# Redundant semaphore waits taken out of a six-layer local-attention kernel on eight cores

### What is the reference?

```python
h = layernorm(x) * (1 + ca) + sa                      # x: 2048 tokens x 128
x = x + ga * causal_attention(h, Wq, Wk, Wv)          # 8 blocks of 256, softmax over the whole block
h = layernorm(x) * (1 + cb) + sb
x = x + gb * six_layers(h)

for i in range(6):                                    # six_layers, on sequences of 256 tokens
    s = shift_tokens(x)                               # half of the channels one token back
    q, k, v = split(s @ Wqkv[i])                      # 16 heads of 64
    q, k = l2norm(q) * q_scale[i], l2norm(k) * k_scale[i]
    q, k = rotary(q), rotary(k)                       # with a scale by position
    x = x + local_attention(q, k, v) @ Wo[i]          # windows of 32, each sees itself and the one before
    xn = layernorm(shift_tokens(x)) * g + b
    a, gate = split(xn @ W1[i] + b1)
    x = x + (a * gelu(gate)) @ W2[i] + b2             # inner width 341
```

### Which lines change?

Calls of `need` and `wait_ge` are taken out where another wait, on the same engine earlier or on the same stage, already implies them. By count these are 191 waiting-only instructions on TensorE, 11 on ScalarE and 77 on VectorE. Some waits become conditional (only at the first tile of a layer, or only for certain tiles); in `scores` the order of the waits is another; for tile 12 on VectorE two parts of `hidden_gated` change places; GpSimd's `scaled_tables` waits for one name in place of four. The arithmetic and everything else in the order of the stages is the same. The core of the diff:

```diff
@@ -756,7 +760,8 @@
 
             def projected(e, part, h, o, c=0):
 
-                pe.wait_ge(s_wqk, 16 * (layer(e) + 1))
+                if opens(e):
+                    pe.wait_ge(s_wqk, 16 * (layer(e) + 1))
                 w = 2048 * slot(e) + 1024 * part + 512 * h
                 return mm(o, tokens_in(e, 0)[:, c:], wqk[:, w:w + 512], start=True, stop=True)
 
...
@@ -764,17 +769,14 @@
 
                 if layer(e) == 0:
                     pe.wait_ge(*((a_xa, 1), (v_edge, 1), (a_xa, 3), (a_xa, 3))[tile(e)])
-                need(pe, "v_xa", tile_in(e))
 
             def queries(e, h):
                 if full(e):
                     arrived(e)
                     if h == 0:
                         need(pe, "v_ms0" if full(e - 1) else "v_ms1", e - 1)
-                    if h == 1:
+                    if h == 1 and not full(e - 1):
                         need(pe, "v_xa", e - 3)
-                        need(pe, "v_qq1", e - 1)
-                        need(pe, "a_sqq1", e - 1)
                     if not packed(e):
                         projected(e, 0, h, pq[h]).then_inc(S["t_pq%d" % h], 1)
                     elif h == 0:
...
@@ -786,10 +788,10 @@
                 if live(e):
                     arrived(e)
                     if h == 0:
+                        need(pe, "v_xa", tile_in(e))
+                    if h == 0 and not full(e - 1):
                         need(pe, "a_KT0", e - 1)
                     if h == 1:
-                        need(pe, "v_kk1", e - 1)
-                        need(pe, "a_sqk1", e - 1)
                         need(pe, "a_y1", e - 2)
                     projected(e, 1, h, pk[h]).then_inc(S["t_pk%d" % h], 1)
 
...
@@ -813,24 +815,13 @@
             def keys_by_channel(e, h):
                 if live(e):
                     need(pe, "g_kn%d" % h, e)
-                    if h == 0:
-                        need(pe, "a_xnT", e - 2)
-                        need(pe, "a_pT0", e - 1)
-                        need(pe, "v_kk0", e)
-                        need(pe, "a_sqk0", e)
-                    if h == 1:
-                        need(pe, "v_h0", e - 2)
-                        need(pe, "v_h1", e - 2)
+                    if h == 1 and e == E - 1:
                         need(pe, "v_h2", e - 2)
-                        need(pe, "a_y0", e - 1)
                     transposed(trk[h], half_of(kc, e, h)).then_inc(S["t_trk%d" % h], 1)
 
             def queries_by_channel(e, h):
                 if full(e):
                     need(pe, "g_qn%d" % h, e)
-                    if h == 0:
-                        need(pe, "v_lnx", e - 2)
-                        need(pe, "a_QT0", e - 1)
                     if h == 1:
                         need(pe, "a_xw", e)
                     if not (packed(e) and h):
...
@@ -839,9 +830,8 @@
             def scores(e, h):
 
                 if full(e):
+                    need(pe, "a_KT%d" % h, e)
                     mask_written(pe, e, h)
-                    need(pe, "a_QT%d" % (0 if packed(e) else h), e)
-                    need(pe, "a_KT%d" % h, e)
                     Q3 = half_of(QT, e, h).rearrange("p (a m) -> p a m", a=PR // 2)
                     K3 = kept(tile(e), h)
                     b = blocks(e)
...
@@ -860,11 +850,8 @@
                 if full(e):
                     need(pe, "g_pn%d" % h, e)
                     if h == 0:
-                        need(pe, "a_KT0", e)
                         need(pe, "v_kk0", e + 1)
-                        need(pe, "a_sqk0", e + 1)
                     if h == 1:
-                        need(pe, "v_lnx", e - 1)
                         need(pe, "a_QT0", e + 1)
                     transposed(prt[h], half_of(pr, e, h), PR // 4 * len(blocks(e))).then_inc(S["t_pT%d" % h], 1)
 
@@ -872,15 +859,10 @@
 
                 if full(e):
                     need(pe, "a_pT%d" % h, e)
-                    need(pe, "a_xw", e)
-                    if h == 0:
-                        need(pe, "a_KT1", e)
+                    if h == 0 and e >= 15:
                         need(pe, "a_QT1", e)
                     if h == 1:
-                        need(pe, "a_pT1", e)
                         need(pe, "v_kk1", e + 1)
-                        need(pe, "a_sqk1", e + 1)
-                        need(pe, "a_y1", e - 1)
 
                     n = PR // 4 * len(blocks(e))
                     for par in range(2):
...
@@ -945,15 +916,12 @@
             def gate(e):
                 if full(e):
                     need(pe, "a_xnT", e)
+                    if opens(e) or not full(e - 1):
+                        pe.wait_ge(s_w1, 16 * (layer(e) + 1))
                     hidden(e, 1, hgp, "t_hg")
 
             def up(e):
                 if full(e):
-                    need(pe, "v_h0", e - 1)
-                    need(pe, "v_h1", e - 1)
-                    need(pe, "v_h2", e - 1)
-                    need(pe, "a_KT1", e + 1)
-                    need(pe, "a_y0", e + 1)
                     hidden(e, 0, hap, "t_ha")
 
             def down(e, j):
@@ -961,10 +929,8 @@
                 if full(e):
                     need(pe, "v_h%d" % j, e)
                     if j == 0:
-                        pe.wait_ge(s_w2, 48 * (layer(e) + 1))
-                        need(pe, "v_xa", e - 1)
-                        need(pe, "v_qq1", e + 2)
-                        need(pe, "a_sqq1", e + 2)
+                        if opens(e) or not full(e - 1):
+                            pe.wait_ge(s_w2, 48 * (layer(e) + 1))
                     c = low(e)
                     k0, kn = FCH[j]
                     o = (slot(e) * 3 + j) * P
...
                     need(act, "t_pk%d" % h, e)
-                    need(act, "v_ssk%d" % h, e - 1)
                     A(half_of(sqk, 0, h), pk[h], ACT.Square).then_inc(S["a_sqk%d" % h], 1)
 
             def window_tokens(e):
...
@@ -1849,9 +1799,8 @@
             def rotary_queries(e, h):
                 if full(e) and not (packed(e) and h):
                     need(dve, "a_sqq%d" % h, e)
-                    need(dve, "g_tab", e)
-                    need(dve, "t_trq%d" % h, e - len(qc))
-                    need(dve, "g_qr%d" % h, e - 1)
+                    if e == 0:
+                        need(dve, "g_tab", e)
                     V.tensor_tensor(heads(half_of(qc, e, h)), heads(pq[h]), table(e, 0), ALU.mult)
                     V.tensor_tensor(heads(half_of(qsn, 0, h)), rot(pq[h]), table(e, 1), ALU.mult)\
                         .then_inc(S["v_qq%d" % h], 1)
...
@@ -1883,16 +1829,14 @@
             def guarded_norms(e):
 
                 if live(e):
-                    for name in ("v_ssq0", "v_ssq1", "v_ssk0", "v_ssk1", "v_rs"):
-                        need(dve, name, e - (name == "v_rs"))
+                    for name in ("v_ssq1", "v_ssk1"):
+                        need(dve, name, e)
                     V.tensor_reduce(nq_g, pairs, AX.X, ALU.max).then_inc(S["v_nx"], 1)
 
             def inverse_norms(e):
 
                 if live(e):
                     need(dve, "a_rsq", e)
-                    for name in ("g_qn0", "g_qn1", "g_kn0", "g_kn1"):
-                        need(dve, name, e - 2)
                     link(V.tensor_tensor(nq_a, nq_g, nq_y, ALU.mult))
                     link(V.scalar_tensor_tensor(out=nq_b, in0=nq_a, scalar=-0.5, in1=nq_y, op0=ALU.mult, op1=ALU.mult))
                     V.scalar_tensor_tensor(out=rk[e % 2], in0=nq_b, scalar=1.5, in1=nq_y, op0=ALU.add, op1=ALU.mult)\
@@ -1901,10 +1845,8 @@
             def inverse_deviation(e):
                 if full(e):
                     need(dve, "a_rsv", e)
-                    need(dve, "v_st", e)
                     link(V.scalar_tensor_tensor(out=nl_a, in0=mv2[:, 1:2], scalar=LN_EPS, in1=nl_y, op0=ALU.add, op1=ALU.mult))
                     link(V.scalar_tensor_tensor(out=nl_b, in0=nl_a, scalar=-0.5, in1=nl_y, op0=ALU.mult, op1=ALU.mult))
-                    need(dve, "v_lnx", e - 1)
                     V.scalar_tensor_tensor(out=rl, in0=nl_b, scalar=1.5, in1=nl_y, op0=ALU.add, op1=ALU.mult)\
                         .then_inc(S["v_rl"], 1)
 
...
@@ -1959,8 +1896,6 @@
             def ffn_statistics(e):
                 if full(e):
                     need(dve, "t_x2", e)
-                    need(dve, "a_rsv", e - 1)
-                    need(dve, "v_lnx", e - 1)
                     link(V.bn_stats(st2, x2p))
                     V.bn_aggr(mv2, st2).then_inc(S["v_st"], 1)
 
...
             def hidden_gated(e, j):
 
                 if full(e):
-                    need(dve, "t_ha", e)
                     need(dve, "a_gel%d" % j, e)
-                    need(dve, "t_w2", e - 1)
+                    if j != 2:
+                        need(dve, "t_ha", e)
                     c = low(e)
                     kn = FCH[j][1]
                     o = 6 * layer(e) + j
...
@@ -2005,8 +1939,6 @@
                     output_residual(e)
                 elif full(e):
```

(43 more changed lines are left out.)

### What does the profiler show before the change?

The page is one execution under the profiler, slowest core; times in us unless marked ns, Lnnn a source line. Parts: engine busy times, 40 slices in busy tenths (PEclk is TensorE's granted clock), DMA queues, the critical chain, the costliest instruction groups (busy, mean ns, idle before and its releaser), DMA issues.

```text
span 447.7 us, 12884 instructions; the slowest of 8 cores (440.8 to 447.7 us)
## 1 busy us (share of the span) xinstructions
PE 414.5 (93%) x4639; PEld 315.5 (70%) x4639; DVE 345.3 (77%) x882; ACT 319.1 (71%) x608; POOL 224.1 (50%) x223
## 2 busy tenths in 40 slices
PE   7999999798999978799998999899998999998896
PEld 6755668465777746567867778688677677676776
DVE  4946574677989787779998998889877879789535
ACT  1667645565888857659788798788896787787764
POOL 0200300348586446766586485476655675664600
PEclk8999999989999998999999999989998999999989
DMA  7885440000002000004000120004000100000000
GB/s 179 247 247 154 153 149 0 1 1 1 9 9 96 3 0 2 14 1 143 1 3 15 34 110 4 5 9 143 2 1 8 43 4 2 1 2 3 3 0 19
DMA packets 20620, 20.40 MB, mean 46 GB/s; under 512 B 6735, under 2 KB 17742, under 8 KB 19790
## 3 DMA queue, kind: packets, MB, share of 16 engines
q1 hardware_dynamic: 20126, 19.25, 14.1%
q10 hardware_dynamic: 432, 0.33, 0.3%
HBM read 19.37 MB, written 0.20 MB: 44 GB/s over the span
## 4 chain that ended last, share of the span: by engine, by line
PE 43%; issue 22%; POOL 14%; DVE 13%; ACT 5%; DMA 1%; DVEq 0%; ACTq 0%; POOLq 0%
PE ps L761 8%; PE ps L547 6%; PE ps L915 6%; PE ps L663 5%; POOL arena L2261 4%; PE ps L890 4%; POOL arena L2282 4%; PE ps L854 3%; PE ps L687 2%; POOL arena L2274 2%; PE ps L640 2%; PE ps L941 2%; PE ps L971 2%; POOL arena L2291 1%; DMA ident<-const_eye 1%
## 5 line engine op out<-in xcount | busy, mean ns | idle before, releaser
L547 PE MATMUL ps<-ident,arena 128*128 128x128 f32 x475 | 78.1, 285 | 15.2 <-DVE arena L1972 7.6
L547 PEld LDWEIGHTS ps<-ident,arena 128*128 128x128 f32 x475 | 57.3, 146 | 39.5 <-issue 16.6
L761 PE MATMUL ps<-wqk,xa 128*128 128x512 f32 (+1 forms) x156 | 78.2, 619 | 1.4 <-issue 0.5
L915 PE MATMUL ps<-arena,wvo 128*128 128x128 f32 (+1 forms) x608 | 76.2, 279 | 0.9 <-ACT arena L1396 0.6
L915 PEld LDWEIGHTS ps<-arena,wvo 128*128 128x128 f32 x608 | 72.3, 195 | 2.5 <-ACT arena L1396 2.2
L2274 POOL TENSOR_TENSOR arena<-arena,small 128x512 f32<-128x512 f32 x34 | 35.5, 1044 | 66.1 <-DVE small L1898 66.0
L2267 POOL TENSOR_TENSOR arena<-arena 128x512 f32<-128x512 f32 x40 | 50.8, 1270 | 12.1 <-DVE arena L1866 12.1
L2291 POOL TENSOR_TENSOR arena<-arena,small 128x512 f32<-128x512 f32 (+1 forms) x38 | 36.3, 955 | 37.1 <-DVE small L1940 37.1
L2261 POOL TENSOR_TENSOR arena<-arena 128x512 f32<-128x512 f32 x34 | 43.3, 1274 | 23.0 <-DVE arena L1856 22.9
L2282 POOL TENSOR_TENSOR arena<-arena,small 128x512 f32<-128x512 f32 x40 | 41.8, 1045 | 4.9 <-DVE small L1898 4.1
L890 PE MATMUL ps<-arena 64*128 64x256 f32 (+1 forms) x304 | 39.8, 379 | 2.1 <-ACT arena L1371 0.9
(11 more groups left out here) (176 smaller groups left out, 803.1 us busy)
## 6 DMA issues: line engine op xcount, KB each, us to landing
wqk<-in_L_ffn_Wqkv SPq DMA_DIRECT2D x6, 1024.0 KB, 6.8
w1b<-in_L_ffn_W SPq DMA_DIRECT2D x6, 341.0 KB, 7.3
arena<-in_L_attn_x SPq DMA_DIRECT2D x4, 256.0 KB, 6.9
KT<-values_by_channel SPq DMA_DIRECT2D x2, 512.0 KB, 10.8
KT<-in_L_ffn_Wo SPq DMA_DIRECT2D x2, 512.0 KB, 9.3
arena<-values_by_channel SPq DMA_DIRECT2D x2, 512.0 KB, 6.6
arena<-in_L_ffn_Wo SPq DMA_DIRECT2D x2, 512.0 KB, 7.6
w2b<-in_L_ffn_W SPq DMA_DIRECT2D x12, 64.0 KB
```

Source lines behind the costliest of these rows:

```text
L547: return nc.tensor.transpose(o, i, ident[0:n, 0:n])
L761: return mm(o, tokens_in(e, 0)[:, c:], wqk[:, w:w + 512], start=True, stop=True)
L915: last = mm(op[:, c:].rearrange("p (w q) -> p w q", q=W), wvo[:, o:o + P], of_head(j), start=(h == FIRST_OUT and j == 0), stop=(h != FIRST ...
```

### How fast was the old version?

| | |
|---|---|
| time, median of 3 | 449.66 us (449.09 to 449.75) |
| profiled execution, its own time | 449.5 us |
| span of its slowest core (core 0) | 447.7 us |
| spans of the 8 cores | 440.8 to 447.7 us |
| TensorE matmuls (PE) busy | 414.5 us, 93% |
| TensorE weight loads (PEld) busy | 315.5 us, 70% |
| VectorE (DVE) busy | 345.3 us, 77% |
| ScalarE (ACT) busy | 319.1 us, 71% |
| GpSimd (POOL) busy | 224.1 us, 50% |
| mean granted TensorE clock, core 0 | 0.973 |

### Did it help?

Change in run time: -1.5%.

The changed kernel took 443.45 us (median of 4, 442.26 to 444.39), the kernel before beside it 449.71 us (449.09 to 449.85): a ratio of 0.9848, with a 95% interval of 0.981 to 0.9887. The range of the prediction, 445.3 to 450.4 us, missed it.

The account below looks back on a forecast made before the run. The prediction took TensorE to bound the kernel where the change acts; 17 tiles x 2.5 exposed waits x 0.03 us gave a gain of 1.3 us, for 448.3 us expected, range 445.3 to 450.4 us.

Parts of the forecast that it names:

- TensorE bounds the tile stages, and a removed wait pays only where it stands still: From 200 to 250 us matmuls cover 47.82 us, VectorE 44.89; removed waits pay only where TensorE or its feeding chain stands.
- the 2.2 us of 50: All the time uncovered on TensorE in the stretch from 200 to 250 us, read as real stops being rare.
- The sequencers run ahead, and five waits ahead of a stage cost nothing: At 248 to 252 us on TensorE and 257.3 us on VectorE, waits are taken while work is in flight, worth nothing.
- the two places that were read: TensorE's projection (L761) and keys_by_channel transposes, 248 to 252 us; VectorE's L1896 at 257.29 us, five waits ahead.
- A stop for VectorE isn't shortened by a removed wait: TensorE's costliest stop, for L1972, 7.6 us in 9 stops, was claimed not to shorten when a wait is removed.
- The nine stops for L1972: TensorE's costliest real stops, 7.6 us in all, the longest 2.5 us; claimed not to shorten.
- Two to three exposed waits per tile, 0.03 us each, 1.3 us in all: In each of 17 full tiles, two to three redundant waits processed after the release: 17 x 2.5 x 0.03 = 1.3 us, 0.3%.
- the sum: Predicted gain over the 17 full tiles: 17 x 2.5 x 0.03 = 1.3 us, or 0.3%.
- A shift of order could cost 2.5 us, for 451.0 us: Other side: earlier starts reorder ScalarE and POOL queues, one L1972 stop grows 2.5 us, 451.0 us; slower given 0.19.

### Why the time fell by 6.3 us and not by 1.3 us

**Main cause.** Waiting-only instructions cost time even though they never waited. The change took out 1372 of them (497 on TensorE, 460 on VectorE, 397 on ScalarE, 18 on GpSimd), and behind short stages and at stops both TensorE and VectorE worked through them at about 0.1 us each (105 ns apart on TensorE, 98 ns on VectorE where each holds two waits) while TensorE stood still. With TensorE's redundant waits alone taken out the kernel took 446.95 us beside 449.46 us (ratio 0.9947), with VectorE's and GpSimd's out and two parts at tile 12 exchanged 445.81 us (0.9913), with VectorE's waits alone out 448.18 us beside 450.0 us (0.9947). With 764 more waiting-only instructions on TensorE, whose waits are met before they are reached, it took 456.33 us. With ScalarE's waits alone out it took 449.18 and 449.75 us, as before.

**How the 6.3 us come about.** A fit of the spans of all cores in the executions of all these kernels to the time that each core spent at the halved clock (twice the span times one minus the mean clock), with one slope and a base for each kernel, gives 0.37 us of span for each us at the lower clock, with a scatter of 1.2 us. The base falls from 437.8 to 434.6 us, 3.3 us; 2.4 of them are seen directly as earlier matmul starts in the tile stages, outside the stretches at the lower clock. Where the other 0.9 us lie isn't shown: ahead of the tile stages the cores of one kernel differ by more than that. The halved time falls from 17.1 to 11.9 us per core, which at 0.37 is 1.9 us. Together 5.2 us, the fall of the mean core (444.2 to 439.0 us), which the fit only divides in two. The last us is the slowest core's, which decides the time: the mean of it fell from 447.7 to 441.6 us.

Point by point:

- *TensorE bounds the tile stages, and a removed wait pays only where it stands still.* Right. The steps that were looked at lie behind short stages or at stops. But the 2.2 us of 50 that the profile showed as uncovered were no bound for the gain: the cores of before range from 0.4 to 2.2 us there, and ahead of the values stage, with its start 0.40 us behind that of the transposition, only 0.13 us shows as uncovered, as the transposition's modelled end takes up 0.27 us, while 0.20 us were there to be gained.
- *The sequencers run ahead, and five waits ahead of a stage cost nothing.* Right at the two places that were read, and they didn't change: 0.86 us from projection to transposes in both kernels. The failing step was to take them for the rule. Each lay behind an operation of 0.4 to 0.7 us. Behind a single transposition (at 370 us) the values stage started 399 ns later before, and 203 ns later without TensorE's redundant waits, within 1 ns on every core. And at a stop of the transposes (at 389 us), where one waiting-only record came at the end of the wait, the gap fell from 1060 to 969 ns.
- *A stop for VectorE isn't shortened by a removed wait.* Wrong. VectorE's own redundant waits stood in the chain that TensorE stopped for: with them out a stop of 1.29 us for the normalised tile (L1972) fell to 1.10 us, and a projection that started 571 ns after the matmul before it started after 212 ns. The nine stops for L1972 that the prediction named did stay nearly as they were, 7.6 us before and 7.3 us after; most of what VectorE's part gave lies elsewhere.
- *Two to three exposed waits per tile, 0.03 us each, 1.3 us in all.* Mis-sized. The 0.03 us were the gap between two dependent operations of VectorE, and not a waiting-only instruction: those stand 0.105 us apart on TensorE. The starts gained 2.4 us in place of 1.3 us; how many waits of a tile were exposed, no run counted. The counts of 191, 11 and 77 were also taken for what goes; they are what stays.
- *The granted clock was left out of the sum.* The mean clock went from 0.981 to 0.9865, worth 1.9 us by the fit, and more on the slowest core. With waits added it was 0.977. That the clock follows from fewer and shorter stops is likely, but it was not isolated: with VectorE's waits alone out it stayed at 0.981, with the order at tile 12 and GpSimd's waits alone changed it was 0.979, and with both together 0.985.
- *A shift of order could cost 2.5 us, for 451.0 us.* By the prediction's own terms, 448.3 and 2.5 us, that is 450.8 us, and it lies above the stated range of up to 450.4 us. It didn't come. The longest stop for the normalised tile stayed at 2.5 us, and the exchange of two parts at tile 12, with GpSimd's shorter list, made no difference (1.0006, 0.9979 to 1.0033).

ScalarE's part adds little or nothing to the others. Without it the kernel took 444.55 us beside 449.1 us (0.9914, 0.9885 to 0.9943), with it the ratio was 0.9848 (0.981 to 0.9887), which leaves room for a difference. But the matmul starts gained 2.4 us in both, the base of the fit is 434.4 us without and 434.6 us with it, and the spans of the mean core are 439.3 and 439.0 us.

### What carries over to other kernels?

Count the waiting-only instructions of each engine in the trace, not only the compute instructions: busy times leave them out, and here there were 690 on TensorE and 539 on VectorE, four of them ahead of one short stage. Those that were looked at cost nothing behind an operation of 0.4 to 0.7 us, and about 0.1 us each behind a short one or at the end of a stop. So look for several waits in front of a stage that follows a single transposition, in a chain of small VectorE operations, or at a stop. Where the granted clock falls behind a stop on TensorE, price that too: here 0.37 us of span for each us at the lower level.

### What did the runs show of the hardware?

- A waiting-only record of TensorE lasts 51 ns and holds up to two waits, but four in a row stood 105 ns apart, and four of them held the next weight load back by about 0.2 us beyond what the release needed.
- On VectorE two records in a row that hold two waits each stand 98 ns apart and last 50 ns. On ScalarE one with one wait lasts 17 ns and two in a row stand 86 or 87 ns apart; 397 records taken out there left the time as it was.
- The gap ahead of the values stage at 370 us is the same on all eight cores within 1 ns (399 before, 203 after), so single places of two traces can be compared far more sharply than the times, whose executions of one kernel spread by over 3 us.
- The clock at the lower level costs less than half of its time: 0.37 us of span for each us. That other engines limit some of the stages would explain it; no run isolates that.
